# Attention rows of a token-level layer in 10 tiles of 106 rows in place of 12 tiles of 88

## The chip, the cores and the metric

The kernel runs on one core of a Trainium2 chip. The metric is the device time of one execution in microseconds (us). Engines: PE is TensorE's matmul, PEld its weight load, DVE VectorE, ACT ScalarE, POOL GpSimd, SP SyncE, which here issues most DMAs.

## The reference, cut to what matters

Token ids are 2 x 2048 with 16 classes. The hidden state of a token depends only on its frame (33 frames per sequence) and its class (16), so there are 33 x 16 = 528 different rows per sequence and 1056 in all. The kernel computes these 1056 rows once and picks the 4096 output rows from them at the end. Per row the reference is:

```
h = concat(emb_table[id], stft_features @ proj_w + proj_b)
a = layernorm(h)
Q1, Q2, K1, K2 = split(a @ Wqkv + bqkv);  V = a @ Wv + bv
attn = softmax(Q1 K1^T * scale) - lam * softmax(Q2 K2^T * scale)
h = h + (attn @ V) @ Wo + bo
x = layernorm(h)
gp = softmax(x @ Wr + br)              # 4 groups, the best 2 (cut at 0.9)
ep = softmax(x @ Wgate + bgate)        # 4 experts in each, the best 2 (cut at 0.9)
tw = renormalised group weight * renormalised expert weight * 0.5
h = h + sum_e tw[e] * (silu(x @ W1[e]) * (x @ W3[e])) @ W2[e]   # 16 experts, H = 512
```

A class of a frame that several tokens share stands as one key, weighted by how many tokens it has (`weight`, the logarithm of the count, is subtracted as a bias from negated scores).

## The kernel before, in words

Each engine has an instruction stream written out by hand in one function (`sync`, `gpsimd`, `scalar`, `tensor`, `vector`), and semaphores order them. The stages are these.

**Front.** One-hots, the spectrum, the table of 112 distinct vectors, its norm, then projections of queries and keys (L881), kept as a high and a low part. `residual_rows(g)` (L851) gets the residual rows of four tiles at a time, in three groups; `values(g)` (L909) gets the value rows of four key chunks at a time, in three groups. `save_h` (L652) and `save_values` (L690) copy them from PSUM. POOL then adds a bias to all residual rows, in three operations over four tiles each (L534).

**Attention.** `RT` = 88 rows are a tile and also a chunk of keys; there are `NT` = 12 tiles and `TB` = 6 per sequence. Each tile belongs to one sequence and sees its 528 keys. For tile t:
- PE `scores(t)` (L920, matmuls at L930 and L931): 2 attentions x 2 halves of 264 keys x a high and a low part, 8 matmuls.
- DVE `weigh_max(t)` (L1269, operation at L1277), once per attention: adds the weight and takes the least value, 88 x 528 elements.
- ACT `exponentials(t)` (L696, L702), once per attention.
- DVE `difference(t)` (L1283; L1286, L1287, L1289): the reciprocals of the sums, their ratio, and the difference of the two, 88 x 528 elements.
- PE: one transpose per key chunk (L989), six per tile, and ACT copies them from PSUM (L747).
- PE `times_values(t)` (L954, L963): one product per key chunk, six per tile; each is two records in the trace.
- ACT `attend(t)` (L705, L711), then POOL `add_residual(t)` (L537), DVE `statistics(t)` (L1292, L1295 and L1296), and the norm: on POOL (L542) for all but the last three tiles, on DVE (L1298) for those.

The order on the engines is a software pipeline. PE does in turn t: `times_values(t-2)`, `scores(t+2)`, transposes of t. DVE does `weigh_max(t+1)`, `difference(t)`, `statistics(t-3)`. ACT does `attend(t-2)`, `exponentials(t+1)`, the copy of t. All but the last turns also have, every second turn from t = 5, a `turn_back(r)` (L934, L940), which transposes two normed tiles, and `logits(r)` (L943, L950).

**Routing.** DVE takes 20 logits per row and works out the choices in about 40 operations per sequence (`route_scores`, `route_order`, `route_second`, `choose`, `route_shares`, `find_places`, `spread_code`), each over all tiles of the sequence at once: a tile has 5 groups of 4 numbers, so most are 88 x 120 elements. PE counts places with triangular matmuls (`count_places`, L997). POOL works out the shares (`spread_shares`, L577) and a part of the lists (`spread_first`, L564). For each of the 4 choices of each of the 12 tiles a one-hot over 128 slots is made, 48 in all: `spread_rows` on DVE (L1402, L1408) in operations over `ROW_BATCH` = 8 of them, and the first `ACT_ROWS` = 16 on ACT (L764 to L769). PE multiplies them into the lists of row numbers (`first_lists`, L1024), and later into the lists of the overflow (`over_lists`, L1103, L1109), 12 matmuls in each of four turns of the expert stage.

SP stores residual rows, normed rows and shares to DRAM (`store_rows`, `store_shares`, L438 to L450), one DMA each per sequence, and loads expert weights: 0 to 4 after the values are saved, 5 to 7 after attention, 8 to 15 when the second gathered batch has landed (L464).

**Experts.** 48 batches of 128 routed rows. POOL gathers them with indirect DMAs (L604) and scatters the results (L610). PE turns a batch (L1064), does `hidden(b)` (L1078, L1084) and `back(b)` (L1099). The number of batches does not depend on the tiles. Before the lists, and after them, PE runs products whose result nobody reads (`WARM_LISTS`, L1053, and `WARM`, L1057).

**End.** The parts are added up and the 4096 output rows are picked (L1132 to L1159).

Of the kernel before, what the change touches and what calls it, by code (L numbers as in the profile page):

```python
# [18 lines left out]
ALU = mybir.AluOpType  # L19
ACT = mybir.ActivationFunctionType  # L20
# [4 lines left out]
D = 128  # L25
# [8 lines left out]
RT = 88  # L34
NT = C // RT
TB = CB // RT
# [28 lines left out]
ROW_BATCH, ACT_ROWS = 8, 16  # L65
# [50 lines left out]
KD_ALL = KD_FIRST + E  # L116
# [30 lines left out]
def dispatch_constants():  # L147
# [4 lines left out]
    k[:, KD_TOK:KD_TOK + B * K * TB] = RT * (b * TB + t)[None, :] + p[:, None] + 1 - C  # L152
# [11 lines left out]
    k[:, KD_FIRST:KD_FIRST + E] = 16 * np.arange(E)  # L164
    return k
# [23 lines left out]
def build(nc, d, scratch, out):  # L189
    with ExitStack() as ctx:  # L190
# [28 lines left out]
        difT = region_b[0:RT, 0:2 * CB].rearrange("p (b j c) -> p b j c", b=2, j=2)  # L219

        NG = NT * (1 + G)
        lg, pr, rank, part2, part3, top1, top2, rn, *wins = carve(region_b[:, 2 * CB:], *[(RT, NG * 4)] * 8,
# [130 lines left out]
        x2T = front("x2T", [D, C])  # L353
# [52 lines left out]
        def _(sp):  # L406
# [28 lines left out]
            by_tile = x2tab[1:1 + C, :].rearrange("(t p) n -> p t n", p=RT)  # L435
            residual = h2tab[0:C, :].rearrange("(t p) n -> p t n", p=RT)

            def store_rows(b):  # L438

                ts = slice(b * TB, (b + 1) * TB)  # L440
                sp.wait_ge(s["h2_ready"], (b + 1) * TB)
                sp.dma_start(residual[:, ts, :], h2row[:, ts, :]).then_inc(s["h2_in"], 16)
                sp.wait_ge(s["x2_ready"], (b + 1) * TB)
                sp.dma_start(by_tile[:, ts, 0:D], x2row[:, ts, :]).then_inc(s["tab_in"], 16)

            def store_shares(b):

                ts = slice(b * TB, (b + 1) * TB)
                sp.wait_ge(s["tw_ready"], b + 1)
                sp.dma_start(by_tile[:, ts, D:XW], tw[:, ts, :]).then_inc(s["tab_in"], 16)  # L450
# [10 lines left out]
            sp.wait_ge(s["logit_done"], NT // 2)  # L461
            sp.wait_ge(s["tab_in"], 16 * 6)
            sp.wait_ge(s["h2_in"], 16 * (B + 1))
# [31 lines left out]
        def _(pool):  # L495
# [118 lines left out]
            pool.wait_ge(s["tab_in"], 16 * 6)  # L614
# [15 lines left out]
        def _(act):  # L630
# [21 lines left out]
            def save_h(g):  # L652

                act.wait_ge(s["hrow_done"], g + 1)
                act.activation(hrow[:, 4 * g:4 * g + 4, :], ps[0:RT, HROW_BANKS[g], :].rearrange("p (t n) -> p t n", t=4),
# [34 lines left out]
            def save_values(g):  # L690

                act.wait_ge(s["vw_done"], g + 1)
                act.activation(vw[:, 4 * g:4 * g + 4, :], ps[0:RT, VW_BANKS[g], :].rearrange("p (t n) -> p t n", t=4),
# [933 lines left out]
```

## Time and profile before

| what | us |
|---|---|
| three timed runs | 267.35, 266.22, 263.30 (median 266.22) |
| the profiled execution, its own time | 264.57 |
| its span | 262.4 |
| PE busy in the span | 233.8 |
| DVE busy | 160.3 |
| ACT busy | 137.4 |
| POOL busy | 136.1 |

The span is what the profiler shows from the first to the last instruction; the time of that execution is 2.2 us more. Starts are counted from the start of the span. A matmul record in the trace has a duration that contains its way through the array; several overlap, so the distance between starts is what a chain of them takes. The chain of waits gives that distance. PEclk is the granted TensorE clock: 1.00 is 2.4 GHz, 0.50 is 1.2 GHz.

### The profile page before, as it was taken

What the parts mean: (1) busy time and instruction counts of PE and PEld (TensorE: products, weight loads), DVE (VectorE), ACT (ScalarE), POOL (GpSimd) and SP (SyncE); (2) the same over time, 40 slices, a digit from 0 to 9 for tenths busy, and PEclk for the clock granted to TensorE, in tenths of its full rate; (3) what the DMA queues carried; (4) which work ended last, traced back from release to release, by engine and by line L of the source; (5) the groups of instructions that cost most, each with busy time, mean ns of one, the idle gap of its engine ahead of it and who ended that gap; (6) DMA issues with size and microseconds to landing.
All of it is one profiled execution on the core that took longest, in us unless ns stands there. A gap on an engine that the chain in (4) does not pass through costs nothing.

```text
span 262.4 us, 5943 instructions
## 1 busy us (share of the span) xinstructions
PE 233.8 (89%) x2005; PEld 221.0 (84%) x2005; DVE 160.3 (61%) x453; ACT 137.4 (52%) x279; POOL 136.1 (52%) x191
## 2 busy tenths in 40 slices
PE   7888986999986076889999999999999999999994
PEld 2665855999875076789999999999999999999994
DVE  5766369999989998567333423454545544454482
ACT  4735477687841750323233366566576576674033
POOL 3050005265675266778776766767776677552000
PEclk9999999999997565899999999999999999999999
DMA  6999300941104842699361111111111141100798
GB/s 187 335 325 284 96 0 12 392 200 40 47 4 126 312 102 67 240 404 412 104 158 46 53 45 54 56 52 48 56 54 54 43 137 60 45 21 32 226 275 241
DMA packets 19156, 35.71 MB, mean 136 GB/s; under 512 B 3718, under 2 KB 11831, under 8 KB 18904
## 3 DMA queue, kind: packets, MB, share of 16 engines
q1 hardware_dynamic: 16048, 28.76, 33.3%
q0 software_dynamic: 3008, 6.56, 8.4%
q8 instruction: 17, 0.28, 0.5%
q14 instruction: 11, 0.09, 0.1%
q10 hardware_dynamic: 72, 0.02, 0.0%
HBM read 26.67 MB, written 8.66 MB: 135 GB/s over the span
## 4 chain that ended last, share of the span: by engine, by line
PE 73%; DVE 15%; ACT 4%; DMA 3%; issue 2%; POOL 1%; SPq 0%; DVEq 0%; ACTq 0%
PE ps L1099 16%; PE ps L1078 16%; PE ps L1084 16%; PE ps L963 5%; PE ps L1159 3%; PE ps L881 2%; DVE region_a L1408 2%; DMA xg<-x2tab_dram,idx 2%; PE ps L1132 2%; PE ps L1064 2%; PE ps L989 2%; PE ps L930 2%; PE ps L931 2%; PE ps L854 2%; PE ps L887 1%
## 5 line engine op out<-in xcount | busy, mean ns | idle before, releaser
L1515 DVE TENSOR_TENSOR hT<-sil,ps 128x512 f32<-128x512 f32 x48 | 33.0, 688 | 65.8 <-ACT sil L783 48.4
L610 POOL DMA_INDIRECT yk_dram<-yg,to x46 | 47.5, 1033 | 29.4 <-DVE yg L1530 27.3
L604 POOL DMA_INDIRECT xg<-x2tab_dram,idx x48 | 48.1, 1002 | 16.4 <-issue 14.3
L1099 PE MATMUL ps<-wall,hT 128*128 (+1 forms) x384 | 51.1, 276 | 0.0
L1099 PEld LDWEIGHTS ps<-wall,hT 128*128 128x128 f32 x384 | 46.7, 192 | 0.2 <-issue 0.2
L790 ACT ACTIVATE w_up<-wall 128x1024 f32 x32 | 33.8, 1057 | 12.9 <-issue 12.9
L776 ACT ACTIVATE xTb<-ps 128x128 f32<-128x128 f32 x48 | 13.3, 278 | 49.6 <-PE ps L1064 49.5
L1084 PE MATMUL ps<-xTb,w_up 128*128 128x128 f32 x256 | 33.8, 275 | 0.0
L1078 PE MATMUL ps<-xTb,w_up 128*128 128x128 f32 x256 | 33.8, 275 | 0.0
L783 ACT ACTIVATE sil<-ps 128x512 f32<-128x512 f32 x48 | 28.1, 585 | 10.6 <-PE ps L1078 10.6
L1084 PEld LDWEIGHTS ps<-xTb,w_up 128*128 128x128 f32 x256 | 31.2, 192 | 0.0
L1078 PEld LDWEIGHTS ps<-xTb,w_up 128*128 128x128 f32 x256 | 31.1, 192 | 0.0
L963 PE MATMUL ps<-vw,region_b 88*88 88x128 f32 x144 | 18.0, 274 | 0.4 <-ACT attended L711 0.4
L702 ACT ACTIVATE region_a<-region_a,mn 88x528 f32<-88x528 f32 x24 | 17.3, 724 | 1.3 <-DVE mn L1277 1.3
L1078 PE MATMUL ps<-xTb,wall 128*128 128x128 f32 x128 | 16.9, 275 | 0.0
L1084 PE MATMUL ps<-xTb,wall 128*128 128x128 f32 x128 | 16.9, 275 | 0.0
L1277 DVE CUSTOM_DVE_ANT_0 region_a<-ps,weight 88x528 f32<-88x528 f32 x24 | 16.0, 701 | 1.4 <-PE ps L931 1.3
L963 PEld LDWEIGHTS ps<-vw,region_b 88*88 88x88 f32 x144 | 15.9, 157 | 0.6 <-issue 0.5
L1084 PEld LDWEIGHTS ps<-xTb,wall 128*128 128x128 f32 x128 | 15.6, 192 | 0.0
L1078 PEld LDWEIGHTS ps<-xTb,wall 128*128 128x128 f32 x128 | 15.5, 192 | 0.0
L534 POOL TENSOR_TENSOR hrow<-hrow,bo 88x512 f32<-88x512 f32 x3 | 3.7, 1279 | 22.5 <-DVE bo L1481 22.5
L1064 PE MATMUL ps<-ident,xg 128*128 128x128 f32 x48 | 13.4, 278 | 1.7 <-DMA xg<-x2tab_dram,idx 1.7
(247 smaller groups left out, 414.2 us busy)
## 6 DMA issues: line engine op xcount, KB each, us to landing
wall<-in_wexp_dram SPq DMA_DIRECT2D x16, 768.0 KB, 8.4
region_b<-yk_dram SPq DMA_DIRECT2D x6, 448.0 KB, 5.5
yk_dram<-blank SPq DMA_DIRECT2D x8, 280.0 KB
out_dram<-wall SPq DMA_DIRECT2D x8, 256.0 KB, 2.6
ids_wide<-in_ids_dram SPq DMA_DIRECT2D x1, 1792.0 KB, 14.9
wvx<-in_wvx_dram SPq DMA_DIRECT2D x2, 516.0 KB, 8.2
wo<-in_wo_dram SPq DMA_DIRECT2D x2, 512.0 KB, 7.3
region_b<-in_pick_dram SPq DMA_DIRECT2D x1, 896.0 KB, 5.4
```

The source lines that it names most:

```text
L604: pool.indirect_dma_start(xg[:, b % NG8, :], None, x2tab, bass.IndirectOffsetOnAxis(idx[:, b:b + 1], 0))\
L610: pool.indirect_dma_start(yk_dram, bass.IndirectOffsetOnAxis(to[:, b:b + 1], 0), yg[:, b % 4, :], None)\
L702: act.activation(e_m[:, t % 2, m, :], s_m[:, t % 2, m, :], ACT.Exp, bias=mn[:, t, m:m + 1], scale=-1.0, accum_out=den[:, t, m:m + 1]).then ...
L783: act.activation(sil[:, b % 2, :], ps[:, b % 2, :], ACT.Silu).then_inc(s["silu_done"], 1)
L790: act.activation(w_up[:, b % 2, :], wall[:, bass.ds(e, 1), 0:2 * H].rearrange("p a n -> p (a n)"), ACT.Copy)\
L963: last = mm(ps[0:RT, 6, 0:D], difT[:, t % 2, j // 3, (j % 3) * RT:(j % 3 + 1) * RT], vw[:, (t // TB) * TB + j, :], start=(j == 0), stop=(j ...
L1064: pe.transpose(ps[:, 6, 0:SL], xg[:, b % NG8, 0:D], ident).then_inc(s["xg_turned"], 1)
L1078: last = mm(ps[:, b % 2, c * SL:(c + 1) * SL], w[:, c * 128:(c + 1) * 128], xTb[:, b % 2, :], start=True, stop=True)
L1084: last = mm(ps[:, 2 + b % 2, c * SL:(c + 1) * SL], w[:, H + c * 128:H + (c + 1) * 128], xTb[:, b % 2, :], start=True, stop=True)
L1099: last = mm(ps[:, 4 + b % 2, 0:D], hT[:, b % 2, c * SL:(c + 1) * SL], w[:, c * D:(c + 1) * D], start=c == 0, stop=c == HC - 1)
L1277: dve.tensor_tensor_reduce(out=s_m[:, t % 2, m, :].rearrange("p (j c) -> p j c", j=2), in0=ps[0:RT, 2 * m:2 * m + 2, 0:KH], in1=weight[:, ...
L1515: dve.tensor_tensor(hT[:, b % 2, :], sil[:, b % 2, :], ps[:, 2 + b % 2, :], ALU.mult).then_inc(s["gate_done"], 1)
```

## The change

A tile has 106 rows and a key chunk 106 keys. Five tiles hold 530 rows and a sequence has 528, so the last tile of a sequence starts two rows early and does two rows that the tile before it has done too. The last key chunk has only 104 keys (`key_span`), so no key counts twice. In routing, the two rows that come again are kept out by two constants: `KD_VALID` is multiplied into the first choice, and `KD_BAR` (1e30 in place of 1) makes the second choice fail. They go to no expert, and the stores leave them out: each store is two DMAs per sequence now, one for four full tiles and one for the 104 rows of the last.

Since five tiles are an odd number, the six transposing turns take 2, 2, 1, 1, 2 and 2 tiles (`TURNS`) and lie in the turns t = 5, 7 and 8 and behind the loop; the logits of turns 1 and 2 both lie at `times_values(7)`. One-hots are 40 in all: 15 on ACT in operations over 5, 25 on DVE in five operations over 5. The constants of the dispatch grow from 745 to 829 columns.

```diff
-RT = 88
-NT = C // RT
-TB = CB // RT
+RT = 106
+TB = -(-CB // RT)
+NT = B * TB
+SHORT = CB - (TB - 1) * RT
+TWICE = RT - SHORT
...
-ROW_BATCH, ACT_ROWS = 8, 16
+ROW_BATCH, ACT_ROWS = 5, 15
...
+KD_VALID = KD_FIRST + E
+KD_BAR = KD_VALID + NT * (1 + G)
+KD_ALL = KD_BAR + NT * (1 + G)
+TURNS = ((0, 2), (2, 4), (4, 5), (5, 6), (6, 8), (8, 10))
+TURN_AT = {5: 0, 7: 1, 8: 2}
+LOGITS_AT = {5: (0,), 7: (1, 2)}
+
+def row_start(t):
+    return t // TB * CB + min(t % TB * RT, CB - RT)
+
+def key_span(j):
+    first = j // TB * CB + j % TB * RT
+    return first, min(RT, (j // TB + 1) * CB - first)
...
+            def store_tiles(table, b, cols, source, arrived):
+                first = b * CB
+                full = TB - 1
+                sp.dma_start(table[first:first + full * RT, cols].rearrange("(t p) n -> p t n", p=RT),
+                             source[:, b * TB:b * TB + full, :]).then_inc(s[arrived], 16)
+                sp.dma_start(table[first + full * RT:first + CB, cols], source[TWICE:RT, b * TB + full, :]).then_inc(s[arrived], 16)
...
             for g in range(3):
...
-                ts = slice(4 * g, 4 * g + 4)
-                pool.tensor_tensor(hb[:, ts, :], hrow[:, ts, :], bo2[:, :].unsqueeze(1).to_broadcast([RT, 4, D]), ALU.add)\
+                n = min(4, NT - 4 * g)
+                ts = slice(4 * g, 4 * g + n)
+                pool.tensor_tensor(hb[:, ts, :], hrow[:, ts, :], bo2[:, :].unsqueeze(1).to_broadcast([RT, n, D]), ALU.add)\
...
-                for t in range(4 * g, 4 * g + 4):
-                    last = mm(ps[0:RT, HROW_BANKS[g], (t % 4) * D:(t % 4 + 1) * D], select[:, t * RT:(t + 1) * RT], table[:, :], start=True, stop=True)
+                for t in range(4 * g, min(4 * g + 4, NT)):
+                    last = mm(ps[0:RT, HROW_BANKS[g], (t % 4) * D:(t % 4 + 1) * D], select[:, row_start(t):row_start(t) + RT], table[:, :], start=True, stop=True)
...
-                    rows = slice(t * RT, (t + 1) * RT)
+                    rows = slice(row_start(t), row_start(t) + RT)
...
                 for j in range(TB):
-                    last = mm(ps[0:RT, 6, 0:D], difT[:, t % 2, j // 3, (j % 3) * RT:(j % 3 + 1) * RT], vw[:, (t // TB) * TB + j, :],
+                    n = key_span(j)[1]
+                    last = mm(ps[0:RT, 6, 0:D], difT[0:n, t % 2, j // 3, (j % 3) * RT:(j % 3 + 1) * RT], vw[0:n, (t // TB) * TB + j, :],
                               start=(j == 0), stop=(j == TB - 1))
...
                 for j in range(TB):
-                    last = pe.transpose(ps[0:RT, 4 + j // 3, (j % 3) * RT:(j % 3 + 1) * RT],
-                                        e_m[:, t % 2, 0, j * RT:(j + 1) * RT], eye[0:RT, 0:RT])
+                    first, n = key_span(j)
+                    last = pe.transpose(ps[0:n, 4 + j // 3, (j % 3) * RT:(j % 3 + 1) * RT],
+                                        e_m[:, t % 2, 0, first:first + n], eye[0:RT, 0:RT])
                 last.then_inc(s["difT_done"], 1)
...
+                dve.wait_ge(s["kd_in"], 16)
                 dve.wait_ge(s["lexp2_done"], b + 1)
...
-                dve.tensor_scalar(chosen[:, 0, gs, :], rank[:, gs, :], 0.0, None, ALU.is_equal)
-                link(dve.tensor_scalar(p1[:, gs], p2[:, gs], 1.0, None, ALU.add))
+                dve.scalar_tensor_tensor(out=chosen[:, 0, gs, :], in0=rank[:, gs, :], scalar=0.0,
+                                         in1=kd[0:RT, KD_VALID + gs.start:KD_VALID + gs.stop].unsqueeze(2).to_broadcast([RT, NG // B, 4]),
+                                         op0=ALU.is_equal, op1=ALU.mult)
+                link(dve.tensor_tensor(p1[:, gs], p2[:, gs], kd[0:RT, KD_BAR + gs.start:KD_BAR + gs.stop], ALU.add))
```

## Rows read from the trace of the kernel before

**Rows 1.** The page, the chain that ended last, by engine.

```profile
PE 73%; DVE 15%; ACT 4%; DMA 3%; issue 2%; POOL 1%; SPq 0%; DVEq 0%; ACTq 0%
```

**Rows 2.** Windows: start and end, length, busy time of PE, PEld, DVE, ACT, POOL, PEclk, DMA.

```profile
30.00:46.00 16.00, 12.37 (x91) 10.36 (x90) 12.32 (x29) 11.26 (x27) 3.75 (x3) 1.00 0.04 8
...
57.00:71.50 14.50, 14.19 (x139) 13.78 (x137) 13.97 (x46) 11.69 (x34) 9.38 (x25) 1.00 0.16 39
```

**Rows 3.** Timeline of DVE, attention: start us, duration, engine line operation, tiles.

```profile
47.58 0.77 DVE L1289 SCALAR_TENSOR_TENSOR region_a<-region_a,ratio 88x528 f32<-88x528 f32 x1
...
56.27 0.77 DVE L1289 SCALAR_TENSOR_TENSOR region_a<-region_a,ratio 88x528 f32<-88x528 f32 x1
...
59.16 0.77 DVE L1289 SCALAR_TENSOR_TENSOR region_a<-region_a,ratio 88x528 f32<-88x528 f32 x1
...
73.06 0.16 DVE L1286 RECIPROCAL rden<-den 88x2 f32<-88x2 f32 x1 [1.05 <-ACT region_a L702]
...
73.72 0.77 DVE L1289 SCALAR_TENSOR_TENSOR region_a<-region_a,ratio 88x528 f32<-88x528 f32 x1
```

**Rows 4.** The chain of waits in order of time: start us, us on the chain, what.

```profile
22.98 0.87 PE ps L854 x8
...
49.03 0.46 PE ps L989 x6
49.48 1.31 PE ps L963 x12
50.80 0.12 PE ps L930
...
119.89 0.89 PE ps L1099 x8
...
122.68 0.35 PE ps L1109 x12
```

**Rows 5.** Groups by line and form: busy us, mean ns of one, idle before.

```profile
L1262 DVE SCALAR_TENSOR_TENSOR xslo<-ps,small,xshi 128x352 fp32r<-128x352 f32 x6 | 3.4, 584 | 0.7 <-ACT xshi L674 0.7
L1262 DVE SCALAR_TENSOR_TENSOR x2hi<-ps,small,x2hi 64x352 fp32r<-64x352 f32 x3 | 1.8, 591 | 5.5 <-ACT x2hi L674 5.5
L1437 DVE TENSOR_TENSOR skipped<-passed,gap 128x512 f32<-128x512 f32 x1 | 0.7, 682 | 0.0
L1426 DVE TENSOR_TENSOR upto<-kd,more 128x256 f32<-128x256 f32 x1 | 0.4, 426 | 0.0
L1408 DVE TENSOR_TENSOR region_a<-slot_at,slot_of 88x1024 f16<-88x1024 f16 x1 | 1.2, 1155 | 0.0
L1408 DVE TENSOR_TENSOR region_a<-slot_at,slot_h 88x1024 f16<-88x1024 f16 x3 | 4.8, 1662 | 0.0
```

**Rows 6.** The page's groups, weight loads: busy us, mean ns of one, idle before.

```profile
L963 PEld LDWEIGHTS ps<-vw,region_b 88*88 88x88 f32 x144 | 15.9, 157 | 0.6 <-issue 0.5
L1099 PEld LDWEIGHTS ps<-wall,hT 128*128 128x128 f32 x384 | 46.7, 192 | 0.2 <-issue 0.2
```

**Rows 7.** Timeline of all engines, before the loop settles: POOL's bias sum beside DVE.

```profile
41.65 3.75 POOL L534 TENSOR_TENSOR hrow<-hrow,bo 88x512 f32<-88x512 f32 x3 [22.47 <-DVE bo L1481]
...
42.87 1.32 DVE L1287 SCALAR_TENSOR_TENSOR ratio<-den,neglam,rden 88x1 f32<-88x1 f32 x1
...
44.23 1.74 DVE L1289 SCALAR_TENSOR_TENSOR region_a<-region_a,ratio 88x528 f32<-88x528 f32 x1
```

**Rows 8.** Windows at the start of the expert stage, columns as in rows 2.

```profile
102.00:104.00 2.00, 2.00 (x11) 2.00 (x11) 1.80 (x8) 0.00 (x0) 1.40 (x2) 0.50 0.00 0
...
106.00:108.00 2.00, 1.63 (x15) 1.63 (x16) 0.88 (x2) 0.64 (x2) 1.39 (x3) 0.93 0.41 77
```

**Rows 9.** Timeline of PE at the start of the expert stage.

```profile
101.56 3.76 PE L1057 MATMUL ps<-ident 128*128 128x128 f32 x16
...
106.54 1.06 PE L1078 MATMUL ps<-xTb,wall 128*128 128x128 f32 x8
...
112.19 0.33 PE L1064 MATMUL ps<-ident,xg 128*128 128x128 f32 x1 [0.91 <-DMA xg<-x2tab_dram,idx]
```

More of the change, by code:

```diff
@@ L151, in dispatch_constants @@
     b, m, t = np.unravel_index(np.arange(B * K * TB), (B, K, TB))
-    k[:, KD_TOK:KD_TOK + B * K * TB] = RT * (b * TB + t)[None, :] + p[:, None] + 1 - C
+    k[:, KD_TOK:KD_TOK + B * K * TB] = np.array([row_start(x) for x in range(NT)])[b * TB + t][None, :] + p[:, None] + 1 - C
     k[:, KD_K:KD_K + B * K * TB] = m
@@ L164, in dispatch_constants @@
     k[:, KD_FIRST:KD_FIRST + E] = 16 * np.arange(E)
+    tile = np.arange(NT * (1 + G)) // (1 + G)
+    again = (tile % TB == TB - 1)[None, :] & (p < TWICE)[:, None]
+    k[:, KD_VALID:KD_VALID + NT * (1 + G)] = np.where(again, 0.0, 1.0)
+    k[:, KD_BAR:KD_BAR + NT * (1 + G)] = np.where(again, 1.0e30, 1.0)
     return k
@@ L352, in build @@
         kc = front("kc", [128, K_ALL])
-        x2T = front("x2T", [D, C])
+        x2T = front("x2T", [D, NT * RT])
         xrow = front("xrow", [RT, NT, D])
@@ L716, in save_turned @@
                 act.wait_ge(s["xh_done"], r + 1)
-                act.activation(x2T[:, r * 2 * RT:(r + 1) * 2 * RT], ps[:, 7, 0:2 * RT], ACT.Copy).then_inc(s["xh_saved"], 1)
+                first, behind = TURNS[r]
+                act.activation(x2T[:, first * RT:behind * RT], ps[:, 7, 0:(behind - first) * RT], ACT.Copy).then_inc(s["xh_saved"], 1)
             def route_exponentials(b):
@@ L914, in values @@
                     pe.wait_ge(s["vw_saved"], 1)
-                for t in range(4 * g, 4 * g + 4):
-                    last = mm(ps[0:RT, VW_BANKS[g], (t % 4) * D:(t % 4 + 1) * D], selS[:, t * RT:(t + 1) * RT],
+                for j in range(4 * g, min(4 * g + 4, NT)):
+                    first, n = key_span(j)
+                    last = mm(ps[0:n, VW_BANKS[g], (j % 4) * D:(j % 4 + 1) * D], selS[:, first:first + n],
                               Pv[:, :], start=True, stop=True)
@@ L937, in turn_back, with logits @@
                     pe.wait_ge(s["xh_saved"], r)
-                pe.wait_ge(s["x2_ready"], 2 * r + 2)
-                for u in range(2):
-                    last = pe.transpose(ps[:, 7, u * RT:(u + 1) * RT], x2row[:, 2 * r + u, :], eye[0:RT, 0:RT])
+                first, behind = TURNS[r]
+                pe.wait_ge(s["x2_ready"], behind)
+                for u in range(behind - first):
+                    last = pe.transpose(ps[:, 7, u * RT:(u + 1) * RT], x2row[:, first + u, :], eye[0:RT, 0:RT])
                 last.then_inc(s["xh_done"], 1)
-            def logits(r):
+            def logits(r, attended_tiles=NT):
                 pe.wait_ge(s["small_in"], 16)
                 pe.wait_ge(s["xh_saved"], r + 1)
-                pe.wait_ge(s["attended_ready"], NT if r >= 3 else 2 * r + 5)
-                for t in (2 * r, 2 * r + 1):
+                pe.wait_ge(s["attended_ready"], attended_tiles)
+                for t in range(*TURNS[r]):
                     last = mm(ps[0:RT, 6, 256 + t * (G + E):256 + (t + 1) * (G + E)], x2T[:, t * RT:(t + 1) * RT], wrg[:, :],
@@ L959, in times_values @@
                     pe.wait_ge(s["attended_ready"], t)
-                if t >= 5 and t % 2 and t < NT - 1:
-                    logits((t - 5) // 2)
+                for r in LOGITS_AT.get(t, ()):
+                    logits(r, t)
                 for j in range(TB):
-                    last = mm(ps[0:RT, 6, 0:D], difT[:, t % 2, j // 3, (j % 3) * RT:(j % 3 + 1) * RT], vw[:, (t // TB) * TB + j, :],
+                    n = key_span(j)[1]
+                    last = mm(ps[0:RT, 6, 0:D], difT[0:n, t % 2, j // 3, (j % 3) * RT:(j % 3 + 1) * RT], vw[0:n, (t // TB) * TB + j, :],
                               start=(j == 0), stop=(j == TB - 1))
```

43 lines of the change are left out of this document (21 added, 22 removed).

## The prediction

> **What bounds the kernel now.** I read the chain of waits first: by share of the span PE carries 73% of it and DVE 15% [rows 1]. In order of time the chain falls into four pieces: a front of mixed engines up to 46 us, attention from 46 to 74 us, a DVE-only piece of routing from 74 to 102 us, and the expert stage on PE to the end. The change touches only the first three and a small thing in the fourth. The expert stage has 48 batches before and after, and I leave it alone but for the lists.
>
> In attention the chain names PE, but the windows say that two engines are nearly full: from 57.0 to 71.5 us PE is busy 14.19 us of 14.5 and DVE 13.97 [rows 2]. So I followed DVE by its timeline. Its last operation per tile, the difference at L1289, starts at 47.58 us for the tile t = 2 and at 73.72 us for t = 11 [rows 3]: 26.14 us for nine steps, 2.90 us each, and two neighbours in the middle are 59.16 - 56.27 = 2.89 us apart. DVE has no gap there except the 1.05 us before the last tile [rows 3]. PE's own work per tile is 8 matmuls of scores at 0.12 (0.98), six transposes in 0.46 and the values in 1.31, together 2.75 us [rows 4]; every second turn it also has the turning of two tiles and logits, about 0.4 us for the pair of turns by my reading of its timeline. That is 2.95 us a turn: PE and DVE run neck and neck. What matters then is what the change does to DVE.
>
> **The change part by part.**
>
> *Two turns of the loop fewer.* DVE's operations per tile work on 528 keys in the free dimension whatever the number of rows. Does a DVE operation with more rows take longer? The low part of the keys (128 rows x 352) takes 584 ns and that of the queries (64 rows x 352) 591 ns [rows 5]: no. So a turn stays at 2.90 us on DVE, and there are seven steps behind t = 2 in place of nine: 2 x 2.90 = 5.8 us less. Bounds: 5.3 (a DVE step drops to PE's 2.75 if DVE were not the bound) and 6.2 (a turn at 3.1).
>
> *PE in the loop.* Scores keep 0.98. A transpose streams 106 columns in place of 88: 0.46 / 6 x 106 / 88 = 0.092, five of them 0.46. The values are five products in place of six: 1.31 x 5 / 6 = 1.09. Together 2.53 us, 0.22 less per tile, and even with turning and logits it stays under DVE's 2.90. PE therefore falls out of the bound and waits for DVE. Where this shows: at the beginning, where DVE waits some 0.2 us for the scores of the fifth tile, and at the last tile, where DVE waits 1.05 us for an exponential [rows 3] that stands behind a late product of PE (PE has fallen 0.4 to 0.6 us behind DVE by then). I take 0.2 + 0.5 = 0.7 us. Bounds 0 and 1.25.
>
> The wider stationary operand is the one thing that speaks against this. A weight load of 88 columns takes 157 ns and one of 128 columns 192 ns, yet with 128 columns eight records of L1099 take 0.89 us on the chain, 0.111 each, while with 88 columns L963 takes 1.31 / 12 = 0.109 [rows 4, 6]: loads lie under the matmuls. The Trainium skill, in "TensorE: Matmul & The Clock Gate", section "LDWEIGHTS (loading the stationary operand)", has a load grow in proportion to its columns, whatever the rows. If the loop's pace were that of its loads, its rule would make each record 106 / 88 as long. This is a rival below; the row of L1099 weighs against it.
>
> *ACT.* The copy of the transposed tile has 636 columns in place of 528, about 0.1 us more per tile. ACT has 0.4 to 0.8 us free per turn, so it costs nothing; if the cover were gone it would be 0.1 x 10 = 1 us.
>
> *POOL's bias sum.* The three sums at L534 take 3.75 us, 1.25 each. Beside them DVE's L1287 takes 1.32 us and L1289 takes 1.74 [rows 7], where L1289 otherwise takes 0.77 [rows 3]. DVE is held up until a POOL operation ends. The third sum has two tiles in place of four, so it is 0.6 us shorter, and DVE's held L1289 ends that much sooner, with nothing else late there (PE waits for exactly this difference). I take 0.6; bounds 0 and 0.97.
>
> *Front.* The third group of residual rows has two tiles in place of four: eight records take 0.87 us on the chain [rows 4], four go, so 0.43. What follows it up to the loop is a chain of projections and copies that all move together. The wider load could cost up to 0.3 us there; bounds 0.1 and 0.5. The first two groups stay at four tiles. The constants grow by a ninth and land a little later; their first reader waits for them but has 6 us until its result is needed.
>
> *Routing on DVE.* Per sequence I counted 14 operations that go from 120 to 100 elements, three at L1326 from 90, 60 and 30 to five sixths of it, and 17 smaller or larger ones: 532 elements fewer. A DVE sum of 512 elements takes 682 ns and one of 256 takes 426 [rows 5], so 1.0 ns an element: 0.53 us, twice 1.06. Against it stand two operations that become ones with a second operand (the first choice and the sum for the bar), 0.05 to 0.1 us more per sequence. I take 0.9; bounds 0.6 and 1.2 (some of these are stretched by POOL now, and POOL's operations shrink too). PE's counting and POOL's shares lie beside this and have more than 0.3 us of slack.
>
> *One-hots.* For the first sequence DVE makes 5 in place of 8: 1.155 us [rows 5] less 384 elements at 1.0 ns, so 0.38 less. For the second, three operations of 1662 ns become four of 640 elements. Alone each would be 0.77, 3.1 in all; the three are stretched by (1.662 - 1.155) x 3 = 1.5 us, POOL's lists beside them being the likely cause, and those shrink to five sixths: 3.1 + 1.27 = 4.35 against 4.99, so 0.6 less. Together 1.0; bounds 0.5 and 1.4. ACT makes 15 in three rounds in place of 16 in two, about the same 7 us, and is done before PE needs them.
>
> *Lists.* PE's last round is five matmuls in place of eight, 0.1 us. In the expert stage L1109 takes 0.35 us for twelve, four times [rows 4]; ten each leave 0.29, so 0.24 us less.
>
> *Stores.* Six more DMAs. SP issues each in about 0.3 us. The one that could be late is that of the second sequence's shares: it is issued 7 us before the first gather, which waits for it. 0.3 us more is hidden, and the transfer of the pick table behind it has more than 1 us left before the gather. Cost 0; without the cover 0.3.
>
> *Sum.* 5.8 + 0.7 + 0.6 + 0.4 + 0.9 + 1.0 + 0.3 = 9.7 us. The profiled execution has a span of 262.4 us and a time of 264.57; it would become 254.9. The three timed runs lie around it (median 266.22); the mean of all four is 265.3, and I put the time at 265.3 - 9.7 = 255.6 us.
>
> **The rivals.**
>
> *A, loads set PE's pace.* Values 1.31 x 5 / 6 x 106 / 88 = 1.31, scores 0.98 x 106 / 88 = 1.18, transposes 0.46: 2.95, and 3.15 with turning and logits. The loop then runs 0.25 slower than 2.90 for eight turns (2.0 us) and the 0.7 is gone: 255.6 + 2.7 = 258.3. For it: loads do grow, 157 to 192 ns [rows 6]. Against it: 0.111 a record with the full 128 columns [rows 4].
>
> *B, given back at the start of the experts.* PE's clock is 0.50 from 102 to 104 us and back at nearly 1 from 106 to 108 [rows 8]; the first expert product starts at 106.54 [rows 9], right behind the return. PE's idle and busy times ahead of it shift with the change, and if the clock came back after the first five groups of eight products (0.89 us each) they would take 4.5 us longer, less the 0.91 us that PE waits for the fourth batch anyway [rows 9]: 3.6, giving 259.2. For it: the return is close. Against it: 16 filler records run just before, 3.76 us [rows 9], and they stay.
>
> *C, slower: the clock falls inside the loop.* PE would now wait for DVE in every turn, 0.1 to 0.4 us of 2.9. At half clock a record of 128 columns takes 3.76 / 16 = 0.235 [rows 8, 9] in place of 0.109, so a tile takes about 5.3 us, 2.4 more than DVE's step. From four slow turns of ten the gain is gone; with seven it is 16.8 lost against 9.7: 272.4. The same page of the Trainium skill, "Part 1: The HAM clock gate", says that idleness throttles the array. Against it: from 30 to 46 us PE was busy only 12.37 us of 16 and had full clock [rows 2]; the loop would leave it over 85% busy.
>
> *D, no change.* The cost of a DVE step goes with rows after all, so ten tiles of 106 cost what twelve of 88 did: 265. The 64 and the 128 rows [rows 5] exclude it but for a surprise.
>
> **How the numbers follow.** The forecast has 0.66, A 0.10, B 0.13, D or several small losses together 0.07, C 0.04. What can be told from no change here is about 2%, 5.3 us, which puts the line at about 260. The forecast, A and most of B are under it: faster 0.85. Within 2% are D and the worse half of B: 0.11. Slower: C, 0.04. The bounds of the terms, taken together and not all at one end, give 252.5 to 258 for the forecast; runs of one kernel spread over 4 us, and the range takes in A and B: 251.5 to 260.5.
>
> **What would show it.** The distance of two L1289 stays at 2.9 us, with ten in place of twelve; PE idles before the transposes for DVE; the 1.05 us before the last tile's L1286 is halved; the held L1289 at the start is near 1.1 us; operations at L1329 take 0.02 us less; list rows take 0.77 us alone; the experts start some 9.4 us sooner with the clock at 1. The prediction is wrong if DVE's step is over 3.0 us, if PE's clock falls in the loop, or if PE waits longer than now for its first batches.

## The result, and the profile after the change

The changed kernel takes 263.94 us in the median (261.21 to 265.2), beside 265.83 us (263.3 to 269.15) for the kernel before in the same series. The ratio is 0.9942, with a 95% interval from 0.9917 to 0.9967: faster by half a per cent, 1.5 us, which is within 2% of no change. (Some executions of either kernel take 1.5% or more above its fastest, at a lower mean clock; the ratios leave them out and the medians do not.) The forecast was 255.6 us, in a range from 251.5 to 260.5. The profiled execution took 263.54 us, with a span of 261.7, 0.7 us less than before; the forecast was 9.7 less. So 9.0 us have to be found.

The page, the chain that ended last by engine, answers to [rows 1]:

```profile
PE 73%; SPq 8%; DVE 7%; ACT 4%; DMA 4%; issue 3%; POOL 1%; DVEq 0%; ACTq 0%; POOLq 0%
```

PE has its 73% as before, but DVE has lost half of its share and SPq, the issuing of DMAs by SyncE, has come in with 8%, where it had 0% before. The timeline of SP shows why (L461 stores the four full tiles of a sequence, L463 its last tile):

```profile
61.60 0.27 SPq L461 DMA_DIRECT2D h2tab_dram<-hrow  x1
61.91 3.72 SPq L463 DMA_DIRECT2D h2tab_dram<-hrow  x1
...
79.54 0.28 SPq L461 DMA_DIRECT2D x2tab_dram<-xrow  x1
79.86 4.94 SPq L463 DMA_DIRECT2D x2tab_dram<-xrow  x1
...
86.21 0.29 SPq L461 DMA_DIRECT2D x2tab_dram<-tw  x1
86.54 8.27 SPq L463 DMA_DIRECT2D x2tab_dram<-tw  x1
94.86 0.26 SPq L461 DMA_DIRECT2D x2tab_dram<-tw  x1
95.16 2.17 SPq L463 DMA_DIRECT2D x2tab_dram<-tw  x1
```

Each store of 106 rows is issued in 0.3 us, and then SP is held for 2.2 to 8.3 us at the next DMA. In the kernel before, a store of the same residual, six tiles of 88 rows, looked like this on SP, and no such hold follows it:

```profile
63.29 0.33 SPq L442 DMA_DIRECT2D h2tab_dram<-hrow  x1
67.82 0.31 SPq L444 DMA_DIRECT2D x2tab_dram<-xrow  x1
```

Windows of the stretch behind this store, the kernel before first, then the changed one (columns as in rows 2; the last two are the DMA share and GB/s):

```profile
63.30:66.00 2.70, 2.70 (x29) 2.70 (x27) 2.59 (x9) 2.29 (x8) 1.72 (x5) 1.00 0.40 100
```
```profile
61.90:65.60 3.70, 3.70 (x37) 3.67 (x36) 3.60 (x12) 2.99 (x9) 2.73 (x8) 1.00 0.13 32
```

A share of 0.13 is what two full DMA engines of 16 give; before, the share was 0.40, at three times the rate. The second sequence's shares (`tw`) are written by POOL at 89.8 us but issued only at 94.86 us (89.79 in the run with the cut store, below), and the first gather of the experts needs them. The longest hold, 8.27 us, stands behind a store of only 26.5 KB (a store of residual or normed rows has 212 KB) with three weight loads issued just ahead of it, so the length of a hold does not go by bytes alone; what sets it was not tested. Timelines of DVE, POOL and PE at the end of routing:

```profile
96.08 0.23 DVE L1453 TENSOR_SCALAR idx<-ps,kd 128x16 int32<-128x16 f32 x1 [0.41 <-PE ps L1068]
```
```profile
100.68 1.24 POOL L632 DMA_INDIRECT xg<-x2tab_dram,idx  x1 [6.43 <-DMA x2tab_dram<-tw]
```
```profile
103.59 0.47 PE L1099 MATMUL ps<-ident,xg 128*128 128x128 f32 x1 [3.94 <-DMA xg<-x2tab_dram,idx]
104.75 0.48 PE L1099 MATMUL ps<-ident,xg 128*128 128x128 f32 x1 [0.68 <-DMA xg<-x2tab_dram,idx]
105.01 1.92 PE L1113 MATMUL ps<-xTb,wall 128*128 128x128 f32 x8
106.72 1.82 PE L1119 MATMUL ps<-xTb,wall 128*128 128x128 f32 x8
108.38 0.27 PE L1099 MATMUL ps<-ident,xg 128*128 128x128 f32 x1
```

The list of places is ready at 96.08 (101.76 before), but the gather starts only at 100.68. POOL stood idle for 6.43 us before it, and what ended last was the store of the shares. Where they are no hindrance it starts 0.5 us behind the list (the run with the cut store, below). So 4.1 us are lost here. The gather starts 5.8 us after the shares were issued, and they were issued about 4.7 us after they were ready: both the hold and the slow landing of a store over few engines are in the 4.1 us, and the runs do not divide them. The first expert product starts at 105.01 against 106.54 before [rows 9], at half pace: 16 records take from 105.01 to 108.38.

Attention, timeline of DVE, answers to [rows 3, 7]:

```profile
44.88 1.19 DVE L1324 SCALAR_TENSOR_TENSOR region_a<-region_a,ratio 106x528 f32<-106x528 f32 x1
...
47.69 0.77 DVE L1324 SCALAR_TENSOR_TENSOR region_a<-region_a,ratio 106x528 f32<-106x528 f32 x1
...
51.64 0.77 DVE L1324 SCALAR_TENSOR_TENSOR region_a<-region_a,ratio 106x528 f32<-106x528 f32 x1
...
57.58 0.77 DVE L1324 SCALAR_TENSOR_TENSOR region_a<-region_a,ratio 106x528 f32<-106x528 f32 x1
...
60.49 0.77 DVE L1324 SCALAR_TENSOR_TENSOR region_a<-region_a,ratio 106x528 f32<-106x528 f32 x1
...
68.11 0.17 DVE L1321 RECIPROCAL rden<-den 106x2 f32<-106x2 f32 x1 [0.61 <-ACT region_a L732]
...
68.56 0.77 DVE L1324 SCALAR_TENSOR_TENSOR region_a<-region_a,ratio 106x528 f32<-106x528 f32 x1
...
70.90 0.26 DVE L1348 TENSOR_TENSOR region_b<-ps,small 106x100 f32<-106x100 f32 x1 [1.15 <-ACT attended L741]
```

In the middle the step is 60.49 - 57.58 = 2.91 us, as forecast, and the wait before the last tile is 0.61 in place of 1.05. But between 47.69 and 51.64 lie 3.95 us: the granted clock falls to 0.50 for one turn. And behind the last difference there is a wait that the kernel before did not have: routing (L1348) starts with 1.15 us of idle time. The windows show the clock (PEclk is the third number from the end):

```profile
46.00:48.00 2.00, 1.78 (x13) 1.81 (x13) 1.93 (x8) 0.70 (x1) 0.00 (x0) 0.72 0.90 276
48.00:50.00 2.00, 2.00 (x11) 2.00 (x11) 0.69 (x2) 1.11 (x4) 0.46 (x1) 0.50 1.00 409
```

PE is full from 48 to 50 us but runs only 11 records, all at the lower level of 1.2 GHz, and DVE is busy 0.69 of 2 us. Ahead of the fall PE had waited 2.02 us for DVE at 46.22 (2.32 us before the change, with the clock kept, so the length of the wait alone does not tell the two apart).

One more loss lies at 18 us, where the change touches nothing. Timeline of PE, changed kernel, and then the same line in the run "best" below:

```profile
17.91 1.86 PE L894 MATMUL ps<-wqkv,awayT 128*112 128x512 f32 x2
```
```profile
17.59 1.02 PE L895 MATMUL ps<-wqkv,awayT 128*112 128x512 f32 x2
```

Before the change it took 1.02 too. With the eight records ahead of it (1.91 us in place of 1.71) that is 1.0 us. The granted clock in the windows is 1.00 in both, and other profiled runs show 1.02 (the cut at row 96) to 1.71 here; what decides it was not tested.

### The profile page after: what moved, and what is told of

Same layout as the page of the kernel before. It is cut to its first block, busy times and chain, and to the rows that moved or that the text cites. A ratio compares the mean times of both kernels' runs of the same rounds, so it can differ in the third digit from the quotient of the medians.

```text
span 261.7 us, 5660 instructions
## 1 busy us (share of the span) xinstructions
PE 229.6 (88%) x1890; PEld 215.9 (82%) x1890; DVE 151.4 (58%) x436; ACT 133.5 (51%) x267; POOL 128.4 (49%) x181
## 4 chain that ended last, share of the span: by engine, by line
PE 73%; SPq 8%; DVE 7%; ACT 4%; DMA 4%; issue 3%; POOL 1%; DVEq 0%; ACTq 0%; POOLq 0%
PE ps L1113 17%; PE ps L1119 17%; PE ps L1134 16%; SPq L463 6%; PE ps L997 4%; PE ps L1194 3%; PE ps L912 2%; PE ps L1099 2%; PE ps L1167 2%; DMA x2tab_dram<-tw 2%; PE ps L885 2%; DVE region_a L1312 2%; PE ps L918 1%; PE ps L1024 1%; PE ps L962 1%
## 5 line engine op out<-in xcount | busy, mean ns | idle before, releaser
L638 POOL DMA_INDIRECT yk_dram<-yg,to x46 | 46.8, 1017 | 31.9 <-DVE yg L1568 29.8
L632 POOL DMA_INDIRECT xg<-x2tab_dram,idx x48 | 46.6, 971 | 20.8 <-issue 14.3
L1113 PE MATMUL ps<-xTb,wall 128*128 128x128 f32 x128 | 17.8, 284 | 0.0
L1119 PE MATMUL ps<-xTb,wall 128*128 128x128 f32 x128 | 17.7, 283 | 0.0
L1119 PEld LDWEIGHTS ps<-xTb,wall 128*128 128x128 f32 x128 | 16.4, 201 | 0.0
L1113 PEld LDWEIGHTS ps<-xTb,wall 128*128 128x128 f32 x128 | 16.4, 201 | 0.0
L732 ACT ACTIVATE region_a<-region_a,mn 106x528 f32<-106x528 f32 x20 | 14.4, 724 | 1.3 <-DVE mn L1312 1.3
L1312 DVE CUSTOM_DVE_ANT_0 region_a<-ps,weight 106x528 f32<-106x528 f32 x20 | 13.4, 704 | 2.5 <-PE ps L963 2.4
L562 POOL TENSOR_TENSOR hrow<-hrow,bo 106x512 f32<-106x512 f32 (+1 forms) x3 | 3.2, 1093 | 23.1 <-DVE bo L1519 23.1
L997 PE MATMUL ps<-vw,region_b 106*106 106x128 f32 (+1 forms) x100 | 13.7, 288 | 0.8 <-ACT attended L741 0.5
L997 PEld LDWEIGHTS ps<-vw,region_b 106*106 106x106 f32 (+1 forms) x100 | 12.2, 181 | 1.2 <-issue 0.6
```

The costliest lines, as they stand in the source:

```text
L632: pool.indirect_dma_start(xg[:, b % NG8, :], None, x2tab, bass.IndirectOffsetOnAxis(idx[:, b:b + 1], 0))\
L638: pool.indirect_dma_start(yk_dram, bass.IndirectOffsetOnAxis(to[:, b:b + 1], 0), yg[:, b % 4, :], None)\
L997: last = mm(ps[0:RT, 6, 0:D], difT[0:n, t % 2, j // 3, (j % 3) * RT:(j % 3 + 1) * RT], vw[0:n, (t // TB) * TB + j, :], start=(j == 0), sto ...
L1113: last = mm(ps[:, b % 2, c * SL:(c + 1) * SL], w[:, c * 128:(c + 1) * 128], xTb[:, b % 2, :], start=True, stop=True)
L1119: last = mm(ps[:, 2 + b % 2, c * SL:(c + 1) * SL], w[:, H + c * 128:H + (c + 1) * 128], xTb[:, b % 2, :], start=True, stop=True)
L1312: dve.tensor_tensor_reduce(out=s_m[:, t % 2, m, :].rearrange("p (j c) -> p j c", j=2), in0=ps[0:RT, 2 * m:2 * m + 2, 0:KH], in1=weight[:, ...
```

## The experiments

Theory 1 had two parts. 1: a store from 106 rows is spread over few DMA engines because of this number of rows, and it is this that holds SP and makes the shares late. 1a: the turn that runs at the lower clock has lost four records of PE (the last group of value rows has two key chunks, not four) and the clock falls for the want of them. The main rival was that SP's holds come from the number of DMAs, since six were added.

**Cut the store at row 96.** The four-tile store is issued as 96 and 10 rows; even more DMAs, the same bytes.

```diff
-sp.dma_start(table[first:first + full * RT, cols].rearrange("(t p) n -> p t n", p=RT),
-             source[:, b * TB:b * TB + full, :]).then_inc(s[arrived], 16)
+rows = table[first:first + full * RT, cols].rearrange("(t p) n -> p t n", p=RT)
+for at, behind in ((0, 96), (96, RT)):
+    sp.dma_start(rows[at:behind], source[at:behind, b * TB:b * TB + full, :]).then_inc(s[arrived], 16)
```

> The changed kernel with the store of a sequence's four full tiles cut at row 96: 96 rows and 10 rows, in place of one DMA over 106 rows; nothing else. Theory 1 (the 106 rows of such a store are spread over 2 of the 16 DMA engines, since 106 = 2 x 53, while 96 go over 16): the DMA share during these stores rises above 0.13, SP's stalls of 3.7, 4.6, 3.8, 4.9 and 2.2 us behind them fall under 1 us, the last shares land within 2.5 us, the first gather starts at most 1 us behind the finished list (now 4.6 us behind it), and the time falls by 4 to 6 us, to 258 to 260. Theory 2 (the slow one is the second store, 104 rows from row 2 on): stalls, gather and time stay as in the changed kernel, 264. Theory 3 (a store of so few bytes per row is slow to land however it is cut): SP's stalls go but the gather still starts 4 us late, 263.

Measured: 258.79 us (258.33 to 259.32), 5.15 us under the changed kernel (of another series), and inside the range that was forecast. SP's timeline and POOL's first gather:

```profile
60.75 0.80 SPq L463 DMA_DIRECT2D h2tab_dram<-hrow  x2
61.59 0.34 SPq L464 DMA_DIRECT2D h2tab_dram<-hrow  x1
```
```profile
96.20 1.24 POOL L633 DMA_INDIRECT xg<-x2tab_dram,idx  x1 [2.34 <-DVE idx L1454]
```

No hold over 1.7 us is left though SP issues more DMAs than in the changed kernel, and the gather is now released by the list, 0.5 us behind it. The rival of the number of DMAs is out, and so is the one that the store of 104 rows is itself the slow one: it is unchanged here and is issued in 0.34 us.

**112 rows.** The changed kernel with `RT = 112` in place of 106, so that tiles overlap more.

> The changed kernel with tiles of 112 rows in place of 106: five per sequence as before, the last begins 32 rows early, key chunks of 112 and one of 80. Theory 1 (stores over 2 engines because of 106 rows): 112 = 7 x 16 and 80 = 5 x 16, so the stores go over 16 engines with the same number of DMAs and the time is 258 to 260, as with the cut at 96 or 0.5 us better. Theory 2 (the store of the last tile, begun behind a row offset, is slow): stays at 264. Rows cost nothing on DVE either way: the step from one L1324 to the next stays 2.9 us.

Measured: 259.68 us (259.41 to 259.92). SP issues the stores in 0.32 and 0.49 us (the first sequence's shares in 0.67 and 1.12), and DVE's step is 2.91 us. More rows cost DVE nothing, and they remove the holds. The time is 0.9 us over the cut at 96, where the same or 0.5 us less was expected; that was not followed.

**The kernel before, with its stores cut into 86 and 2 rows.** Theory 1 backwards: 86 is twice a prime, as 106 is.

```diff
+PARTS = ((0, 86), (86, 88))
-sp.dma_start(residual[:, ts, :], h2row[:, ts, :]).then_inc(s["h2_in"], 16)
+for at, behind in PARTS:
+    sp.dma_start(residual[at:behind, ts, :], h2row[at:behind, ts, :]).then_inc(s["h2_in"], 16)
```

> The kernel before, 12 tiles of 88 rows, with each store of 88 rows cut into 86 rows and 2. 86 = 2 x 43. Theory 1: the 86 rows go over 2 engines, the DMA share beside them is about 0.13, and SP is held up 3 to 6 us at the DMA behind each of them, as in the changed kernel. The shares of the second sequence are issued 7 us ahead of the gather here, so the time is the same within 1% or up to 2 us longer. Theory 2 and 3: the 86 rows are stored as fast as the 88 were, SP issues each in about 0.3 us, no stall.

Measured: 272.84 us (272.08 to 277.28), about 7 us over the kernel before (265.83 in the series of the result; in the series of this run six executions of it took 268.35 to 269.23 and one 263.22), where at most 2 us were expected. The profiled execution is the one of 277.28 us. Its first gather:

```profile
113.66 1.24 POOL L608 DMA_INDIRECT xg<-x2tab_dram,idx  x1 [8.68 <-DMA x2tab_dram<-tw]
```

The first four stores, two pieces each, hold SP for 5.2, 6.6, 5.0 and 7.4 us. The kernel before gets the changed kernel's holds from a cut of its stores alone, and the DMA share behind the first of them is 0.11 to 0.15. I had allowed it 2 us because the shares had 7 us to spare; the holds add up on one queue ahead of the shares, and the list (ready at 106.55) waits more than 6 us for them.

**Cuts at rows 53 and 90.** The same edit as at 96, to tell a rule of divisors from one of size or of multiples of 16.

> As the run with the store cut at row 96, but cut at row 53, into two stores of 53 rows (a prime number of rows). Theory 1 (the number of DMA engines that share a store divides its number of rows): each half lies on one engine, so the same bytes take twice as long as in the uncut store (which held SP 3.7 to 8.3 us at about 2 of 16 engines); the two halves may lie on the same engine or on two. The mean DMA share in the holds is 0.06 to 0.13, and the time is 263 us at the least, up to 270. Rival (a transfer of fewer rows is quick because it is small): no holds over 2 us, 258 to 259.5 us.

> The same cut at row 90 (90 and 16 rows). Theory 1: 90 has the divisor 15, so no hold over 1 us and 258 to 260 us. Rival (only counts that are a multiple of 16 are spread over many engines): holds of over 2 us at a low DMA share and 261 us or more.

Measured: 287.68 us with 53, 260.36 us with 90, one execution each. The store of 53 rows on SP, and a window in it; then the store of 90:

```profile
61.69 3.92 SPq L463 DMA_DIRECT2D h2tab_dram<-hrow  x2
65.65 5.05 SPq L464 DMA_DIRECT2D h2tab_dram<-hrow  x1
```
```profile
62.00:66.00 4.00, 4.00 (x40) 3.98 (x39) 3.90 (x14) 3.29 (x10) 2.88 (x9) 1.00 0.07 18
```
```profile
61.92 0.84 SPq L463 DMA_DIRECT2D h2tab_dram<-hrow  x2
62.81 0.40 SPq L464 DMA_DIRECT2D h2tab_dram<-hrow  x1
```

Each store of half the size holds SP about as long as the whole one did (3.9 and 5.1 us against 3.7), so the same bytes take twice the time, at a share of 0.07, which is one full engine of 16; 90, no multiple of 16, is free. It is the divisors. The cost of 53 was past my upper end of 270.

The share while a store is moving tells the same (with 90, 96 and 112 rows the window also holds the smaller stores issued right behind). For the kernel before and for 112 rows:

```profile
64.30:65.50 1.20, 1.20 (x13) 1.20 (x12) 1.13 (x5) 0.79 (x3) 0.46 (x2) 1.00 0.67 163
```
```profile
62.40:63.40 1.00, 1.00 (x11) 1.00 (x11) 0.93 (x5) 0.32 (x1) 0.62 (x2) 1.00 0.97 232
```

| rows of the store | 53 | 106 | 86 | 88 | 90 | 96 | 112 |
|---|---|---|---|---|---|---|---|
| largest divisor up to 16 | 1 | 2 | 2 | 11 | 15 | 16 | 16 |
| that, of 16 | 0.06 | 0.13 | 0.13 | 0.69 | 0.94 | 1.00 | 1.00 |
| DMA share measured | 0.07 | 0.13 | 0.11 to 0.15 | 0.67 | 0.88 | 0.95 | 0.97 |

The Trainium skill has this rule, in "DMA: Bandwidth & Descriptors", section "Why a DMA increments its semaphore by 16 and not by 1": the number of engines is the largest up to 16 that divides the size of the slowest dimension on both sides. By it 106 rows get 2, 53 get 1, 90 get 15, 96 and 112 get 16 and 88 get 11. The traces agree: the shares, from 0.07 to 0.97, lie in the order of the rule and within 0.06 of it; the 0.40 with 88 rows above is the mean of a window that holds idle time too, and within it the share is 0.67. I had not weighed the rule in the prediction.

**Fillers in the slow turn.** Products of the unit matrix with itself into an unused part of PSUM, ahead of PE's wait in turn 1. Eight and two of them on top of the cut at 96; two on the uncut changed kernel; eight in the kernel before.

```diff
+if t == 1:
+    for _ in range(2):
+        mm(ps[:, 5, 384:512], eye, eye, start=True, stop=True, skip_group_check=True)
 pe.wait_ge(s["dif_ready"], t + 1)
```

> The cut stores (96 and 10 rows) as in split96, and 8 products of the identity with itself (16 records) whose result nobody reads, which PE runs in the turn t = 1 ahead of its wait for the difference, where it idles 2.0 us now. Theory 1 (that idle stretch lets the granted clock fall to 0.50 for some 4 us from 46 us on, and the tiles behind it pay 2 to 2.5 us for it): the clock stays 1.00 from 44 to 60 us, the values of the first tile take 1.1 in place of 2.1 us, DVE does not wait for the scores of the fifth tile, and the time is 2.0 to 2.5 us below split96, 256.5. Theory 2 (DVE sets the pace anyway and catches up): the clock stays up and the time is within 0.5 us of split96, 258.8.

> As fill8 with 2 products (4 records, 0.44 us) in place of 8: this gives PE back just the four records of value rows that the change takes out of this turn. Theory 1a (the change itself makes the clock fall, by the work that it took from PE at this place): the clock stays up and the time is as with fill8. Theory 1b (the 2 us of waiting are what counts, in the kernel before too): the clock falls as in split96, 258.8, or in part of the executions.

> The changed kernel with its stores uncut and only two filler products in turn 1. If clock and store are separate terms, the differences come 1.7 to 2.4 us earlier in the loop, but the second sequence's shares still wait behind the held stores: the time is 262 to 263.5 us, 0.5 to 2 below the changed kernel. Rival (the store's holds are fixed to the queue, and the loop's gain is wholly eaten because the shares come at the same time whatever the loop does): 263.5 to 264.5, no change.

> The kernel before, 12 tiles of 88, with the same 8 filler products in the turn t = 1. Theory 1 (part of its executions lose 2 to 5 us to the same fall of the clock, which is why its times spread from 263 to 269 us): the spread narrows and the median falls by 1 to 3 us, to 263 to 265. Theory 2 (the spread has another cause): median and spread stay.

Measured: 258.4 us (256.33 to 260.04) with eight and 258.16 us (256.51 to 260.33) with two, four executions each, in two clusters, about 256.5 and 260, of which only the lower was expected (256.5); 262.15 us for the uncut kernel with two, ratio to before 0.9905 (0.9861 to 0.9949); 265.76 us in the kernel before, ratio 1.0012 (0.9978 to 1.0046). The uncut kernel with two fillers, windows and DVE's timeline:

```profile
46.00:48.00 2.00, 2.00 (x21) 2.00 (x19) 1.93 (x8) 1.26 (x3) 0.12 (x1) 1.00 0.87 347
48.00:50.00 2.00, 2.00 (x21) 2.00 (x20) 1.92 (x7) 1.85 (x6) 0.34 (x1) 1.00 1.00 411
```
```profile
47.20 0.77 DVE L1327 SCALAR_TENSOR_TENSOR region_a<-region_a,ratio 106x528 f32<-106x528 f32 x1
...
49.73 0.77 DVE L1327 SCALAR_TENSOR_TENSOR region_a<-region_a,ratio 106x528 f32<-106x528 f32 x1
```

Two products keep the clock at 1.00, and the step that took 3.95 us takes 2.53. That they do it is shown: in the profiles of the six versions with 106 or 112 rows and no fillers in turn 1 the clock falls between 44 and 50 us, and in the five with fillers it stays at 1.00 there. The time of the uncut kernel falls by 1.8 us (the stretch from the held difference to the list is 1.4 us shorter; the rest is the stretch at 18 us, faster in this profile), as expected from two separate terms: the gather still starts 4.6 us behind the list, 98.72 against 94.14. The intervals of the two ratios, 0.9861 to 0.9949 and 0.9917 to 0.9967, overlap.

Why the clock falls is not shown. Part 1a holds only as far as that four records, as many as the change took away, keep the clock up. The loss of four records is not needed for the fall. The profile of the kernel before with its stores cut into 86 and 2 rows has all its records, waits 2.30 us before the same turn and loses the clock there too:

```profile
46.00:50.00 4.00, 2.24 (x14) 2.27 (x15) 3.92 (x8) 0.79 (x2) 1.04 (x1) 0.76 0.68 229
50.00:54.00 4.00, 4.00 (x23) 3.97 (x22) 1.73 (x7) 2.00 (x6) 0.46 (x1) 0.50 1.00 415
```

So the fall can come in the kernel before as well, and the change may only have made it the usual case. Fillers leave the median of the kernel before where it was; but of its 13 executions in that series five took 267.8 us or more, and of the ten with fillers none took more than 266.9, a narrower spread, as theory 1 had it. Whether those five had lost the clock in this turn was not traced.

The clock also falls at 68 us in some profiles, with fillers (two on the cut store, second line) and without (the cut store alone, first line), so that fall is not the price of holding the clock at 46 us:

```profile
68.00:72.00 4.00, 3.94 (x23) 3.69 (x24) 2.31 (x10) 1.32 (x3) 2.21 (x5) 0.63 0.00 0
```
```profile
68.00:72.00 4.00, 4.00 (x20) 3.72 (x20) 1.42 (x7) 1.26 (x3) 1.40 (x5) 0.50 0.00 0
```

It is longer in the profiles with fillers, both of which are of the slower cluster: with two fillers the list came 30.1 us behind the last difference (67.04 to 97.10), without them 28.0 (67.71 to 95.67), and in "best" below 27.6 (65.93 to 93.48). So in that execution more was given back than the loop had gained.

**Warm products ahead of the experts, 11 in place of 8,** on the cut at 96.

> As split96 with 11 in place of 8 filler products behind the lists (1.4 us more at half clock). Theory 1 (the first expert products run at 0.50 because PE idles between the end of the filler and the first gathered batch): PE is busy up to the first batch, the clock is back for the first expert products, L1114's first eight records take under 1.2 us (now 1.71), time 0.5 to 1.3 us below split96. Theory 2 (the clock comes back at its own time after a stretch of work that cannot be shortened like this): the first products stay slow and the time is the same or 0.5 us longer.

Measured: 258.19 us (257.93 to 259.16), 0.6 under the cut alone with the ranges overlapping. The first expert product comes at 101.93 us, later than the 100.55 of the cut alone (0.6 us of it lies ahead of the list), but at full pace (eight in 1.12 in place of 1.92). The clock is back as theory 1 has it; that this makes the kernel faster is not shown.

**Fillers late in the loop too,** 4, 8 and 8 in turns 7 to 9, with two in turn 1 and 11 warm products.

> The cut store, two filler products in turn 1, 11 warm products ahead of the experts, and now also fillers (4, 8 and 8 products) in the turns 7, 8 and 9 of the loop, where TensorE waited and the clock fell at about 68 us in the slower of the two clusters of the run with two fillers. Theory 1 (what is left between the cut store's time and the forecast is the clock: loop start, loop end, start of the experts): the clock stays at 1.00 from 44 us to about 76 us in all runs, the slower cluster is gone, and the time is 255 to 256.5 us, close to the forecast of 255.6. Rival (the clock falls a fixed part of the time whatever TensorE does, so holding it in one place moves the fall to another): the fall moves behind 76 us or to the first experts and the time stays at 257.5 to 260, in two clusters.

Measured: 259.89 us (259.32 to 262.71). Theory 1 failed. The clock stays at 1.00 to 76 us, as it says, and is then 0.50 from 80 to 100, and the experts begin at 101.35, 3.1 us later than in "best" below. That looks like the rival, but it is not shown: in "best" the clock falls at 76 us as well, only it comes back for a time between 88 and 94. And 1.1 of the 3.1 us are lost in the loop at full clock, where the late fillers stand in DVE's way (1.50 us of waiting before the last tile in place of 0.62). One execution had a mean clock of 0.965, as high as the quick ones of "best", and still took 259.65 us.

**The same without the late fillers.**

> The store cut at row 96, two filler products in turn 1 and 11 warm products ahead of the experts, without the late fillers. Theory (what the late fillers did was to move a fall of the clock behind 76 us, so that the experts began at the lower clock): 256 to 256.8 us in the quicker of the two clusters, 259 to 260 in the other, whose start of experts comes a little earlier than with 8 warm products; median 256.5 to 259. Rival (11 warm products cost as much as they bring once the loop holds its clock): median over 259, as with the late fillers.

Measured: 257.97 us, ratio to before 0.9726 (0.9632 to 0.9819), of four runs 256.18, 256.23, 259.7 and 259.79. The one of 256.18 is the profiled one, span 254.3: the only profile in which the stores, the loop and the start of the experts are all undisturbed (between 76 and 96 us its clock too is 0.50 for most of the time, as in the kernel before a little later). DVE's and PE's timelines:

```profile
43.73 1.19 DVE L1328 SCALAR_TENSOR_TENSOR region_a<-region_a,ratio 106x528 f32<-106x528 f32 x1
...
65.93 0.77 DVE L1328 SCALAR_TENSOR_TENSOR region_a<-region_a,ratio 106x528 f32<-106x528 f32 x1
...
68.27 0.26 DVE L1352 TENSOR_TENSOR region_b<-ps,small 106x100 f32<-106x100 f32 x1 [1.15 <-ACT attended L742]
...
93.48 0.23 DVE L1457 TENSOR_SCALAR idx<-ps,kd 128x16 int32<-128x16 f32 x1 [0.41 <-PE ps L1072]
```
```profile
98.23 1.06 PE L1117 MATMUL ps<-xTb,wall 128*128 128x128 f32 x8
...
104.14 0.33 PE L1103 MATMUL ps<-ident,xg 128*128 128x128 f32 x1 [1.16 <-DMA xg<-x2tab_dram,idx]
```

All four lie under every execution of the kernel before (263.22 or more) and of the changed kernel (261.21 or more). Against the cut at row 96 alone (258.33 to 259.32) no gain is shown: two of the four are quicker than it and two, at 259.7 and 259.79, slower.

## Why the prediction was wrong, step by step

The step that failed is **Stores**: "Six more DMAs. SP issues each in about 0.3 us. [...] Cost 0; without the cover 0.3." I counted instructions and not how each is spread. A store of 106 rows goes over two DMA engines and holds SP for 2.2 to 8.3 us. The stores cost 4.1 us by the gather's wait in the profile and 5.15 us by the cut at 96, which alone brings the time into the range (258.79 us). The cover that I named, 7 us between the issue of the second sequence's shares and the first gather, was eaten by SP's holds and by the slow landing of the shares themselves.

The other steps, each against the profile of the changed kernel and, for a run without those losses, against "best":

| step | forecast | changed kernel | "best" |
|---|---|---|---|
| end of the held difference (before 45.97) [rows 7] | 44.97 | 46.07 | 44.92 |
| last difference (before 73.72) [rows 3] | 66.2 | 68.56 | 65.93 |
| list ready (before 101.76) | 92.3 | 96.08 | 93.48 |
| first expert product (before 106.54) [rows 9] | 97.1 | 105.01 | 98.23 |
| span (before 262.4) | 252.7 | 261.7 | 254.3 |

The first line is the forecast's 0.4 of the front and 0.6 of POOL's bias: both right to 0.1 us by "best" (0.50 and 0.55; the held difference takes 1.19 in place of 1.74), and then 1.1 lost in the changed kernel, nearly all of it the stretch at 18 us.

**Loop and PE's slack** (5.8 and 0.7): from the end of the held difference to the last one the forecast has 21.2 us, "best" 21.0, the changed kernel 22.5. The terms were right; the clock takes 1.3 to 1.5 us of them. That is rival C's mechanism, which had a chance of 0.04, with one slow turn and not seven. I wrote "PE would now wait for DVE in every turn" and looked at the mean load of 30 to 46 us; it fell in the one turn from which the change took four records, though the cause is open, as said above. Rival A is out: ten values' records take 1.09 to the next one's start at full clock, so loads of 106 columns set no pace. Rival D is out by the steps of 2.91 us.

**Routing and one-hots** (0.9 and 1.0): the one-hots gave 0.40 and 0.69, together 1.1 (0.76 in place of 1.16; four in 4.14 in place of three in 4.83). The routing operations gave 0.6, not 0.9. Against both stands a wait that I did not see, 1.15 us before L1348. In the changed kernel the first sequence has an odd number of tiles, and PE makes the logits of its last tile in the last turn of the loop, ahead of the values of tile 7; in the profile it stood 0.65 us just before them. DVE's L1348 waits until tile 7 is attended, and that copy (L741) is now late. "Best" has it as well, so it belongs to the change and not to clock or stores. It was read, not tested by a run.

**The start of the experts.** Rival B's mechanism is there in the changed kernel: 16 records at the lower clock cost 1.6 us, while the 0.91 us of the fourth batch [rows 9] is gone, 0.7 net. With the clock at full in "best" the wait is back, as 1.16.

Sum for the changed kernel, against the forecast span: front 1.1, loop 1.3, the new wait 1.2, routing 0.3, stores 4.1, experts 0.7: 8.7 of 9.0 us. The rest I can't place. The quicker runs of "best" (256.2) lie within 1 us of the forecast of 255.6, with 1.2 us of unforeseen wait and 0.3 of the routing still in them; in part that is luck of the base, since the forecast from the profiled execution alone was 254.9, and "best" has fillers that the forecast does not. So "best" speaks for the terms of the sum, not for the number.

## What to carry to other kernels

When a tile's number of rows changes, look at every DMA that has it as its first dimension: a number with a large divisor up to 16 (88, 90, 96, 112) is cheap, twice a prime or a prime (86, 106, 53) is dear, and a cut at 96 mends it at the price of one more DMA. A "cover" on an in-order queue must be held against what is issued ahead of it, all of it summed. And where a change makes an engine less busy, look at the turns with the longest wait one by one, not at the mean: here two idle products in one of them were worth 1.4 us.

## What the runs showed of the hardware that was not expected

The store of 106 rows moved at 32 GB/s with a DMA share of 0.13 and the one of 53 rows at 18 GB/s and 0.07, where the one of 88 had 163 GB/s and 0.67 while it moved; the queue of SP, not only the transfer, is held by the first two. The granted clock has more than one course for the same program: the run with two fillers and the cut store gives 256.5 or 260 us with mean clocks of 0.965 or 0.934. A wait of PE of 2.3 us before the same turn was followed by a fall in one profile and not in another. At 18 us the same two records took from 1.02 to 1.86 us in the profiles of different versions while the windows show a granted clock of 1.00.
